# Issuing the prologue's ten loads from ScalarE's DMA queue instead of SyncE's

**Profile.** The page is one execution under the profiler, slowest core; times in us unless marked ns, Lnnn a source line. Parts: engine busy times, 40 slices in busy tenths (PEclk is TensorE's granted clock), DMA queues, the critical chain, the costliest instruction groups (busy, mean ns, idle before and its releaser), DMA issues. The chain is left out here.

```text
span 2080.8 us, 38154 instructions
## 1 busy us (share of the span) xinstructions
PE 2020.0 (97%) x13819; PEld 1356.6 (65%) x13850; DVE 1514.1 (73%) x3912; ACT 1025.6 (49%) x2321; POOL 291.3 (14%) x351
## 2 busy tenths in 40 slices
PE   4899999999999999999999999999999998999998
PEld 3567777777777777777777777777777773444443
DVE  5976666666666666777777777777766676988885
ACT  6753444444444444434344444444333336999996
POOL 0000000000000000000000000000000014666664
PEclk9999999999999999999999999999999999999999
DMA  9433443434443534354545464545443363444453
GB/s 308 117 67 84 91 92 83 98 85 100 81 103 77 104 81 104 78 121 100 122 102 120 102 122 102 121 102 122 82 98 77 92 140 82 116 115 117 115 115 87
DMA packets 520892, 219.61 MB, mean 106 GB/s; under 512 B 469888, under 2 KB 473984, under 8 KB 520576
## 3 DMA queue, kind: packets, MB, share of 16 engines
q1 hardware_dynamic: 520704, 217.17, 45.8%
HBM read 82.84 MB, written 23.07 MB: 51 GB/s over the span
## 5 line engine op out<-in xcount | busy, mean ns | idle before, releaser
L637 ACT ACTIVATE QK<-ps 128x512 f16<-128x512 f32 x256 | 152.7, 597 | 938.4 <-PE ps L1095 938.4
L1095 PE MATMUL ps<-xcT,w_k 128*128 128x256 f16 x3072 | 379.3, 274 | 5.5 <-DVE w_k L849 5.5
L1095 PE MATMUL ps<-xcT,w_q 128*128 128x256 f16 x3072 | 379.3, 274 | 2.8 <-DVE w_q L849 2.0
L1106 PE MATMUL ps<-w_v,xcT 128*128 128x512 f16 x1536 | 371.3, 379 | 10.0 <-DVE VO L817 7.6
L1147 PE MATMUL ps<-w_o,OT 128*128 128x512 f16 x1536 | 376.2, 381 | 3.3 <-DVE w_o L849 3.3
L1095 PEld LDWEIGHTS ps<-xcT,w_q 128*128 128x128 f16 x3072 | 301.5, 98 | 93.0 <-DVE w_q L849 2.4
L1095 PEld LDWEIGHTS ps<-xcT,w_k 128*128 128x128 f16 x3072 | 301.4, 98 | 41.2 <-DVE w_k L849 5.6
L916 DVE SCALAR_TENSOR_TENSOR QK<-ps,QK 128x512 f16<-128x512 f32 x256 | 176.7, 690 | 181.7 <-ACT QK L637 181.4
L645 ACT ACTIVATE Pf<-ps,nb_,bscl 128x256 f32<-128x256 f32 x512 | 283.1, 561 | 42.7 <-DVE nb_ L896 42.4
L1147 PEld LDWEIGHTS ps<-w_o,OT 128*128 128x128 f16 x1536 | 150.9, 98 | 183.5 <-issue 6.4
L921 DVE SCALAR_TENSOR_TENSOR OT<-ps,OT 128x256 f16<-128x256 f32 x256 | 108.6, 424 | 187.4 <-ACT OT L652 187.4
(11 more groups left out here) (145 smaller groups left out, 1857.4 us busy)
## 6 DMA issues: line engine op xcount, KB each, us to landing
area<-in_x_dram SPq DMA_DIRECT2D x32, 512.0 KB, 4.1
area<-in_ctx_dram SPq DMA_DIRECT2D x16, 512.0 KB, 3.7
PT<-Ps SPq DMA_TRANSPOSE x512, 2.5
x<-area SPq DMA_DIRECT2D x16, 512.0 KB, 3.0
VO<-in_L_ffn_w_gate_dram SPq DMA_DIRECT2D x32, 256.0 KB, 2.9
VO<-in_L_ffn_w_up_dram SPq DMA_DIRECT2D x32, 256.0 KB, 2.9
VO<-in_L_ffn_w_down_dram SPq DMA_DIRECT2D x32, 256.0 KB, 3.5
out_dram<-area SPq DMA_DIRECT2D x32, 256.0 KB, 2.4
```

Of the source, the lines that this page charges most:

```text
L1095: done = nc.tensor.matmul(QKp[i % 2][:, side * S:(side + 1) * S], w[:, i // Q, pw, kt, i % Q * P:(i % Q + 1) * P], xcT[:, par, side, pm, k ...
L1106: done = nc.tensor.matmul(bank[:, :], xcT[:, par, 1, pm, kt, t * P:(t + 1) * P], w_view["v"][:, group, pw, kt, :], start=(kt == 0 and (pm, ...
```

**Old kernel.**

| what | before |
|---|---|
| median of 3 runs | 2082.12 us (2080.56 to 2082.12) |
| the profiled execution's own time | 2082.56 us |
| its span in the trace | 2080.8 us |
| mean granted TensorE clock | 0.995 |
| TensorE matmul busy | 2020.0 us (97%) |
| VectorE busy | 1514.1 us (73%) |
| ScalarE busy | 1025.6 us (49%) |
| GpSimd busy | 291.3 us (14%) |
| SyncE's and all other plain DMA traffic (q1) | 217.17 MB, 45.8% of 16 engines' span |
| TensorE busy in the first 10 us, the second, the third | 0.56, 0.59, 7.91 us |
| TensorE busy between 130 and 170 us | 40.00 us |

**Computes.**

```python
x = x + tanh(g_xattn[0]) * xattn(layernorm(x), ctx, Wq, Wk, Wv, Wo)   # 16 heads of 128
x = x + tanh(g_ffn[0]) * ffn(layernorm(x), w_gate, w_up, w_down, ln_weight)

def xattn(q_in, kv_in, Wq, Wk, Wv, Wo):       # Wq, Wk, Wv 512 x 2048, Wo 2048 x 512
    q, k, v = q_in @ Wq / sqrt(128), kv_in @ Wk, kv_in @ Wv     # then split into heads
    return concat_heads(softmax(q @ k.T) @ v) @ Wo
def ffn(x, w_gate, w_up, w_down, ln_weight):  # bit_linear: 8-bit activations, ternary weights
    h = silu(bit_linear(x, w_gate)) * bit_linear(x, w_up)
    return bit_linear(rms_norm(h, ln_weight), w_down)
```

**Patch.** The ten loads that stood in SyncE's program before, between and behind the first two `turn` calls are now the first ten instructions of ScalarE's program. Their order among each other, their sources, targets and semaphores stay. SyncE begins with `turn(0, 1)`, the transposes of c.

```diff
@@ SyncE
-            load_c(0)
-            load_x(0)
-            load_weight("k", 0)
-            load_weight("q", 0)
-            load_weight("v", 0)
             turn(0, 1)
-            load_weight("v", 1)
-            load_weight("v", 2)
             turn(0, 0)
-            load_weight("v", 3)
-            load_weight("k", 1)
-            load_weight("q", 1)
             load_c(1)
             load_x(1)
@@ ScalarE
         @block.scalar
         def _(act):
+            def first_load(n, c):
+                src, to = w_dram[n][:, :, c * 512:(c + 1) * 512], as_split(staged(n, c))
+                act.dma_start(to, src).then_inc(w_in[n][c], 16)
+
+            act.dma_start(craw[:, :, :], c_tiles[0]).then_inc(c_in, 16)
+            act.dma_start(xraw[:, :, :], x_tiles[0]).then_inc(x_in, 16)
+            for n, c in (("k", 0), ("q", 0), ("v", 0), ("v", 1), ("v", 2), ("v", 3), ("k", 1), ("q", 1)):
+                first_load(n, c)
+
             def split_x(b):
```

**Outcome.** New time over old: 1.002, so close to no change.

| | before | after |
|---|---|---|
| median of 14 runs each | 2082.12 us (2080.56 to 2084.16) | 2086.43 us (2085.49 to 2087.78) |
| ratio after to before, 95% interval | | 1.002 [1.0013, 1.0028] |
| span in the trace | 2080.8 us | 2083.9 us |
| TensorE busy in the first 30 us | 9.05 us | 1.49 us |

The kernel is 4.3 us slower. Of the 29 executions of the kernel before that the first four experiments are compared with, two took 4339.81 and 4893.8 us and are left out of the ratios. ScalarE's issues first, in the timeline of its DMA queue (ACTq) and of ScalarE after; they answer to the earlier trace rows. Columns: start us, us, engine, line, operation, in brackets the idle time before and what ended it.

A forecast was written before the change was run, and what follows sets the result against it. The prediction took ScalarE's chain of dependent steps to bound the prologue: 8 - 2.7 - 1.4 = about 4 us, plus 1 us for transposes, 5 us on 2082.1. Forecast 2087 us, range 2081 to 2092 us.

The forecast's parts named there:

- A full queue holds the issuer: Prologue, ScalarE's ten issues: about 4 MB can queue, so the last of 9 MB ends near 16 us.
- ScalarE starts 7 to 9 us late: Prologue: held by its issues, ScalarE starts its chain 7 to 9 us late; the split of c began at 8.22 us.
- Waits that come back, 2.7 us for k1's chunk and 1.4 us for the first Wo chunk: ScalarE's earlier waits, 2.73 us for k1's chunk and 1.45 us for the first Wo chunk, vanish because the data will be there.
- 1 us for transposes that share the DMA engines: Prologue: transposes now share the engines with a second queue, which adds 1 us.
- What the prologue loses is kept to the end: From about 130 us on TensorE is never idle, so any prologue loss or gain should stay to the end.

The follow-up runs named there:

- the first four experiments: Against the changed kernel: five loads back on SyncE, 2081.71 us; last five spread, 2087.56; table load earlier, 2085.71. Against the kernel before: ScalarE held for v0, 2085.85.

**Why the prediction was right, and what it left out.**

The forecast was 2087 us, slightly slower; measured were 2086.43 us against 2082.12 us. The ratio, 1.002, lies on the border between a change within 0.2%, to which it gave a chance of 0.38, and a slower kernel, 0.54. The main cause of the 4.3 us: 9 MB of loads are asked for at once, ahead of the turns (DMA transposes) of c and x that TensorE needs first, where before the turn of c came after 4 MB and the rest stood behind it. That makes two things late at once, and in runs with one of them alone the loss was about as large: ScalarE, which issues the loads and is held by the full queue, and the turn of c, which is through only near 29.2 us. TensorE begins with k at 29.66 us instead of 20.50 us. About 4.3 us of these 9 are given back, mostly by loads that are then there in time.

- **A full queue holds the issuer.** The prediction read a limit of about 4 MB from one issue of 2.44 us and put the last issue's end near 16 us. It ended at 16.04 us. By then 5.3 MB had moved by the slices of the DMA view (4.85 MB to 15.0 us and 1.04 us at 388 GB/s), so 9.44 - 5.26 = 4.2 MB stood in the queue; when k1's issue ended it was 4.9 MB by the same sum. The limit is thus near 4.2 MB, but not sharp. With the same ten loads issued from SyncE the hold was the same, to 16.0 us.
- **ScalarE starts 7 to 9 us late.** It was 9.14 us. The prediction took 8 us in its sum and left out most of the table load, which came behind the held issues. The Trainium skill, "ScalarE: Activation LUTs", section "What ACT_TABLE_LOAD costs", puts one at about 1283 ns; the trace shows 1.28 us and agrees.
- **Waits that come back, 2.7 us for k1's chunk and 1.4 us for the first Wo chunk.** Both did: the delay shrank by 2.84 us at k1 and by 1.56 us at the first Wo chunk. Two small terms were missing, 0.84 us less where ScalarE first copies a product out and 0.92 us more where ScalarE now waits for v's scale. The full sum is 9.14 - 0.84 - 2.84 + 0.92 - 1.56 = 4.82 us, beside 5 forecast and 4.3 measured.
- **1 us for transposes that share the DMA engines.** This is the step that failed, in kind and not only in size; the prediction named no row for it. In the changed kernel it cost nothing visible, as TensorE waited for ScalarE's and VectorE's split of k0 to the last. But it was no small addition: it is a second cause, as large as the first. With ScalarE freed, and all ten loads issued from SyncE ahead of the turns, TensorE waited 14.54 us for the turn of c and began at 29.45 us; the kernel took 2086.21 us against 2080.89. The turn was through near 29.2 us whether it was asked for at 16.12 us (there), at 18.96 us (the changed kernel) or at 17.58 us (with the table load moved ahead of the held issues, 2085.71 us). With the last five loads spread over ScalarE's work it split c at 8.12 us, TensorE began at 27.02 us, and the kernel took 2087.56 us against 2081.85.
- **A late ScalarE alone is enough too.** With all loads where they had been in SyncE's program and ScalarE held to 13.92 us, the kernel took 2085.85 us against 2081.85. The loads behind the turn of c came late there too, as a consequence, so this is the price of a late ScalarE with all that hangs on it.
- **Both away, the loss is away.** With the first five loads on ScalarE and the other five back behind the turns the kernel took 2081.71 us against 2081.85.
- **What the prologue loses is kept to the end.** It was, in the main: the delay was 4.75 us at 117.63 us and still at 1646.72 us. The prediction had TensorE never idle from about 130 us on; between 1700 and 1750 us, where the feed-forward part begins, it was busy for 44.05 of 50 us before, and there the delay of the profiled executions fell to 3.18 us, with a granted clock of 0.83 before and 1.00 after between 1715 and 1735 us.

So the forecast came out near the measured time by one of two causes that overlap. That it priced the other at 1 us and still came close was luck: by its account, issues spread over ScalarE's work should have saved most of the loss, and they cost 5.7 us. The Trainium skill, "DMA: Bandwidth & Descriptors", section "Issuing engines are not separate DMA queues", says that DMAs of all issuing engines run on the same 16 DMA engines and interleave, and that several issuers save only the time to initiate. The traces agree on the first: the highest of the first slices moved 412 GB/s before and 411 after, and most of those up to 27 us after 384 to 393. On the second the section calls that time usually small beside the DMA. The first four issues agree, 0.42 to 0.53 us each; all ten took 15.3 us, from 0.72 to 16.04 us, because the queue was full, and there the measurement decides.

Left open: how much of the delay of a turn is due to loads asked for ahead of it and how much to loads asked for later in the other queue. The one run that touches it issued the last five loads from ScalarE behind the squares and splits. It took 2088.07 us, and q waited 8.51 us for the turn of x, but these loads also went out earlier than before, v3, k1 and q1 at 16.38 to 18.94 us instead of 21.94 to 23.63.

**What to carry to other kernels.**

Before moving loads forward or to another engine, count the bytes that are outstanding when each later DMA is asked for: in these runs the short transfer that the first compute waits for landed only when much of what was in flight was through, in the same queue or in the other. Loads that stand behind a critical transfer in one engine's program leave it alone; moved to another queue they can delay it. And an engine with compute of its own should not issue more than the queue takes without a hold.

**What the runs showed of the hardware.**

- An issue took 0.4 to 0.7 us while little was outstanding, and up to 4.6 us with 4.2 MB and more in the queue, alike on ScalarE and SyncE.
- ScalarE's issues run beside its activations: with the loads spread over its work, two loads were issued from 8.13 us on while the split of c ran from 8.12 us, and that split was not slower. With the last three loads behind the splits of k0 and q0 in the program, they were issued from 16.38 us on, beside the split of k0. But an activation that stood behind a held issue came after it: the table load at 16.07 us, after the issue that ended at 16.04 us.
- A turn of c, two DMA transposes, landed a median 4.9 us after its issue with 4 MB asked for ahead of it, and 13.4 us after it with the other five loads asked for beside it.
